# Narrower last chunk in eight groups, one projection a unit earlier, two groups' state sums in one product

## Chip, cores and metric

The kernel runs as one program on all 8 cores of a Trainium2 chip (two dies of four cores). The metric is the device time in microseconds of the slowest core, as the median of several runs. Each core works on its own batch row and 512-token block; the cores do not exchange data.

## The reference, cut to what matters

```python
x = x + layernorm(attn(layernorm(x)))        # x: 2 x 2048 x 256, 16 heads of 16 channels
x = x + layernorm(ffn(layernorm(x)))         # 256 -> 768 (silu gate * up) -> 256

# attn, per head:
y  = softmax(causal(q k^T / 4)) v            # v is the normed input itself
e  = v[1:] - y[:-1]                          # next value minus what attention gave
ka = sigmoid(0.02 * k2 / 4);  qa = -leaky_relu(-q[1:] / 4, 0.02)
y2 = tril(qa ka^T) e                         # linear attention: a running state sum(ka^T e)
out = (y + y2) @ W_proj
```

A core owns 512 query rows, but the linear part needs `e` of all earlier tokens, so it also computes the softmax attention of every earlier block of its batch row.

## The kernel before

**Stretches, groups, units.** The 2048 queries are cut into five stretches: three of 512 (the earlier blocks) and two of 256 (the core's own block in halves). In each stretch the 16 heads are four groups of four heads, so there are 20 groups, `q` = 0 to 19. A group is worked in units. In the 512-query stretches a unit is one chunk of 128 keys (the last unit holds two, of 256 and 128 queries); a group has 3, 7 or 11 units. In the 256-query stretches (groups 12 to 19) a unit holds two chunks of keys side by side, 256 columns each; a group has 7 or 8 units. Units are numbered through all groups: 0 to 11 are the first stretch, 12 to 39 the second, 40 to 83 the third, 84 to 143 the halves.

**What a unit does.** For each of two halves (two heads each): TensorE forms the scores (L1098), ScalarE takes their exponent (L607), GpSimd zeroes what lies above the diagonal where a chunk touches it (`affine_select`, L547). TensorE multiplies the probabilities of the unit two before with the values (L1115). There are two score buffers (one per half) and three probability buffers, so the scores of a half wait for the exponent of the same half of the unit before.

**Steps.** All other work is cut into named steps that `schedule()` puts behind a unit by hand; each engine runs through the same list in order. A step with a PSUM result takes the two `aux` banks in turn (`bank_of`), and waits until the step two places before has been read. The names that matter here:
- `S (n, s)`: projects block `n` to keys or queries (L1155); ScalarE rounds the result to half precision (L635), VectorE takes the remainder (L753), its maximum (L726) and, after `s` = 3, the products of the maxima (L764, L769).
- `B (n,)`: TensorE sums these products by head (L1250); VectorE turns them into a flag (L774 to L781). The flag of block 1 is read into a register by TensorE (`load_flag`) in unit 11, between the two halves of its scores, and by VectorE too.
- `T (q,)`: TensorE turns the attended values to token rows (L1255); VectorE divides (L840 to L848); GpSimd then forms `e` (L556).
- `G (q,)`: for groups of the 512-query stretches, the increment of the state: four products of `ka` and `e` over 128 tokens each in fp32 (L1264); VectorE adds them to the state (L854, L856). `M (q,)` is the same for the core's own groups.
- `Y (q,)`: state times `qa` (L1284), two fp32 products of 128 x 128 by 128 columns.

SP's queue issues all DMAs in an order written out by hand; the keys and queries of block 1 for groups 4 and 5 are its issues at L422 and L424, and the scores of unit 12 wait for them.

`e` holds two groups (even and odd `q`), each padded from 16 to 32 channels per head, with an even group's channels in the lower and an odd one's in the upper half.

Of the kernel before, what the change touches and what calls it, by code (L numbers as in the profile page):

```python
# [23 lines left out]
P = 128  # L24
# [6 lines left out]
HG = 4  # L31
# [13 lines left out]


NT = 3
ROWS = D * NT
# [53 lines left out]
def schedule():  # L102
# [15 lines left out]
    def add(q, places):  # L118
        steps.extend((FIRST[q] + u, name, args) for u, name, args in places)


    add(0, [(u, "F", (0, u)) for u in range(2)] + [(1 + i // 2, "R", (0, i)) for i in range(TPB)])
    add(0, [(3, "X", (1, 0)), (3, "X", (1, 1)), (4, "S", (1, 0)), (5, "S", (1, 1)), (7, "S", (1, 2)), (9, "S", (1, 3)), (10, "B", (1,))])
    q = NG
# [12 lines left out]
    for q in range(GROUPS):  # L137
        if q < NG:
            add(q + 1, [(3, "T", (q,)), (5, "G", (q,))])
        elif q < OWN_Q:  # L140
            add(q + 1, [(3, "T", (q,)), (6, "G", (q,))])
        else:
            a = UNITS[q] - (2 if q == OWN_Q else 4)
            add(q, [(a + c, "A", (q, c)) for c in range(CPH)])
            late = q >= OWN_Q + NG
            add(q + 1, [(2 + late, "T", (q,)), (4 + late, "M", (q,)), (5 + late, "y", (q,)), (6 + late, "Y", (q,))])
# [68 lines left out]
def layer(nc, t):  # L215
# [3 lines left out]
    with ExitStack() as ctx:  # L219
# [23 lines left out]
        y = sb("y_padded", [P, 2, TPB, HG, PAD], F32)  # L243
        e = sb("e_padded", [P, 2, TPB, HG, PAD], F32)
        run = sb("state", [P, NG, CG], F32)
# [96 lines left out]
        def chunks_of(q, u):  # L342

            if PACK[q] > 1:
                return [(k * LEN[q], PACK[q] * u + k) for k in range(PACK[q])]
            return [(0, u), (-2 * P, u + 1)] if u == UNITS[q] - 1 else [(0, u)]
# [18 lines left out]
        def step_up(engine, name, *args):  # L365

            engine.wait_ge(up[bank_of(name, *args)], use_of(name, *args))
# [14 lines left out]
        with nc.Block() as block:  # L382
# [137 lines left out]
            def _(pool):  # L520
# [28 lines left out]
                def next_minus_y(q):  # L549
                    k = LEN[q] // P  # L550
                    step_read(pool, "T", q)
                    pool.wait_ge(v_in[q % 2], 16 * (q // 2) + 16)
                    if q > 1:

                        step_up(pool, "G" if q - 2 < OWN_Q else "Y", q - 2)
                    nc.gpsimd.tensor_tensor(e[:, q % 2, 0:k, :, place(q)], vnext[:, q % 2, 0:k].rearrange("p i (j d) -> p i j d", d=D), y[:, q % 2, 0:k, :, place(q)], ALU.subtract).then_inc(e_ready, 1)  # L556
# [11 lines left out]

                for k, (tile, value) in enumerate(((va, 1.0), (e, 0.0), (y, 0.0), (mcols, 0.0), (gm, 0.0), (run, 0.0))):
                    at_least(pool, pads, k)  # L570
                    nc.gpsimd.memset(tile[:], value).then_inc(pads, 1)
# [24 lines left out]
            def _(act):  # L596
                exp_scale = act.alloc_register("exp_scale")

                def exp(q, u):
                    unit = FIRST[q] + u  # L600
                    t0, t1 = 0, PACK[q] * LEN[q]
                    if PACK[q] == 1:
                        t0 = min(at + first_query(q, chunk) for at, chunk in chunks_of(q, u))
                    for half in range(2):
                        act.wait_ge(scores_up, 2 * unit + half + 1)
                        at_least(act, pv_done, unit - PRING + 1)
                        nc.scalar.activation(pr[:, unit % PRING, half, :, t0:t1], s_ps[:, 2 * half:2 * half + 2, t0:t1], ACT.Exp, scale=exp_scale).then_inc(probs_ready, 1)  # L607
# [94 lines left out]
            def _(dve):  # L702
# [147 lines left out]
                def added(q):  # L850
                    g = q % NG
                    bank, done, use = taken("G", q)
                    if q < NG:
                        nc.vector.tensor_copy(run[half_of(q), g], bank[half_of(q), 0:CG]).then_inc(done, 1)  # L854
                    else:
                        nc.vector.tensor_tensor(run[half_of(q), g], run[half_of(q), g], bank[half_of(q), 0:CG], ALU.add).then_inc(done, 1)  # L856

# [230 lines left out]
            def _(pe):  # L1088
                def scores(q, u, half):
                    unit = FIRST[q] + u  # L1090

                    at_least(pe, probs_ready, 2 * unit + half - 1)
                    pair = q % NG * 2 + half
                    for at, chunk in chunks_of(q, u):
                        t0 = first_query(q, chunk) if PACK[q] == 1 else 0
                        for odd in range(2):
                            of = slice(odd * ROW_HALF, odd * ROW_HALF + KROWS)
                            last = nc.tensor.matmul(s_ps[:, 2 * half + odd, at + t0:at + LEN[q]], ks[of, pair, chunk * P:(chunk + 1) * P], qs[of, pair, OFF[q] + t0:OFF[q] + LEN[q]],  # L1098
                                                    start=True, stop=True)
                    last.then_inc(scores_up, 1)  # L1100
# [102 lines left out]
                def step(name, args):  # L1203
# [52 lines left out]
                    elif name in ("G", "M"):  # L1256
# [4 lines left out]

                        for r, chunks in enumerate([TPB] if name == "G" else range(1, CPH + (q < GROUPS - NG))):
                            for c in range(chunks):
# [190 lines left out]
```

## Time and profile before

| | us |
|---|---|
| median of 3 runs | 384.21 (384.17 to 385.65) |
| the profiled execution | 384.6 |
| its span on the slowest core (core 0) | 382.9 |
| spans of the eight cores | 379.5 to 382.9 |
| TensorE busy on core 0 | 354.5 (93%) |
| ScalarE busy on core 0 | 298.9 (78%) |

The profiled execution is 1.7 us longer than its span on the slowest core, and 0.4 us above the median. The chain that ended last runs over TensorE for 78% of the span and over ScalarE for 9%.

### The profile page before, as it was taken

Reading aid. Unit: us, or ns where it says so; the run is one execution under the profiler, and the core shown is the slowest. Engines: PE = TensorE matmul, PEld = TensorE weight load, DVE = VectorE, ACT = ScalarE, POOL = GpSimd, SP = SyncE. Lnnn points to the kernel's source line nnn. Section 1 sums busy time; section 2 is a strip of 40 time slices with the busy share of each in tenths; the row PEclk is TensorE's granted clock in tenths of the full one; section 3 lists DMA queues with packets and bytes.
Section 4 is the critical chain, followed back from the end, with each engine's and each line's share of the span. In section 5 each row is a group of like instructions: output and inputs, shape, how many; then the busy total and the mean of one; then the engine's idle time right before and its main releaser. Section 6 shows DMA issues by size and latency. Waiting matters only on the chain.

```text
span 382.9 us, 9027 instructions; the slowest of 8 cores (379.5 to 382.9 us)
## 1 busy us (share of the span) xinstructions
PE 354.5 (93%) x3544; PEld 150.9 (39%) x3544; DVE 160.2 (42%) x456; ACT 298.9 (78%) x346; POOL 88.7 (23%) x186
## 2 busy tenths in 40 slices
PE   6879989999999999999999999999999999997982
PEld 2434334433323322233222345445454555544461
DVE  4686546453525225462070122222125644442735
ACT  2479767888899998889999998989988897793040
POOL 7305450512222040020302232210200132202010
PEclk9999998999999999999999999999999999999988
DMA  7856787215321201352042625021000000000000
GB/s 178 133 174 163 205 205 162 73 44 130 98 50 41 84 0 43 84 137 58 0 161 53 168 56 175 15 43 50 2 9 3 9 3 9 2 29 2 1 0 32
DMA packets 35398, 27.56 MB, mean 72 GB/s; under 512 B 11129, under 2 KB 34426, under 8 KB 35346
## 3 DMA queue, kind: packets, MB, share of 16 engines
q1 hardware_dynamic: 35354, 26.96, 27.9%
q8 instruction: 30, 0.49, 0.5%
q14 instruction: 14, 0.11, 0.1%
HBM read 16.46 MB, written 10.49 MB: 70 GB/s over the span
## 4 chain that ended last, share of the span: by engine, by line
PE 78%; ACT 9%; issue 6%; DVE 6%; POOL 0%; DVEq 0%; ACTq 0%; POOLq 0%
PE o_ps L1115 30%; PE s_ps L1098 20%; ACT probs L607 7%; PE aux_ps L1155 6%; PE s_ps L1313 3%; PE aux_ps L1264 3%; PE aux_ps L1255 2%; PE aux_ps L1167 2%; PE aux_ps L1185 2%; PE aux_ps L1306 1%; PE s_ps L1185 1%; PE aux_ps L1175 1%; PE aux_ps L1178 1%; PE aux_ps L1284 1%; PE aux_ps L1241 1%
## 5 line engine op out<-in xcount | busy, mean ns | idle before, releaser
L607 ACT ACTIVATE probs<-s_ps 128x1024 f32<-128x1024 f32 (+1 forms) x288 | 272.4, 990 | 36.6 <-PE s_ps L1098 32.0
L1115 PE MATMUL o_ps<-probs,v_and_one 128*32 128x256 f32 (+3 forms) x1728 | 147.7, 444 | 0.4 <-POOL probs L547 0.4
L1098 PE MATMUL s_ps<-q_stack,k_stack 52*128 52x256 f16 (+3 forms) x864 | 109.6, 306 | 10.4 <-ACT probs L607 6.8
L1098 PEld LDWEIGHTS s_ps<-q_stack,k_stack 52*128 52x128 f16 x864 | 31.8, 93 | 122.3 <-ACT probs L607 63.5
L547 POOL TENSOR_SCALAR_AFFINE_SELECT probs<-probs 128x256 f32<-128x256 f32 x128 | 50.1, 409 | 120.4 <-ACT probs L607 120.3
L1115 PEld LDWEIGHTS o_ps<-probs,v_and_one 128*32 128x32 f32 x1728 | 41.5, 109 | 43.4 <-issue 28.1
L556 POOL TENSOR_TENSOR e_padded<-v_next,y_padded 128x256 f32<-128x256 f32 (+1 forms) x20 | 12.7, 633 | 122.7 <-DVE y_padded L848 119.5
L1155 PE MATMUL aux_ps<-xn_t_parts,w_parts 128*128 128x512 f16 x96 | 24.6, 381 | 1.3 <-DVE xn_t_parts L975 1.0
L833 DVE COPY o_t<-o_ps 128x512 f32<-128x512 f32 (+1 forms) x20 | 11.6, 582 | 23.6 <-PE o_ps L1115 23.4
L741 DVE TENSOR_SCALAR parts_sb<-aux_ps 128x512 f16<-128x512 f32 x10 | 6.9, 692 | 32.6 <-PE aux_ps L1155 23.8
L840 DVE TENSOR_SCALAR inv_sum<-aux_ps 128x16 f32<-128x16 f32 (+1 forms) x20 | 3.4, 171 | 34.7 <-PE aux_ps L1255 34.7
L753 DVE SCALAR_TENSOR_TENSOR parts_sb<-aux_ps,parts_sb 128x512 f16<-128x512 f32 x18 | 12.4, 689 | 9.6 <-ACT parts_sb L635 9.3
L1013 DVE SCALAR_TENSOR_TENSOR local_products<-aux_ps,qa_unscale,before 128x512 f32<-128x512 f32 x16 | 12.0, 748 | 10.3 <-PE aux_ps L1278 10.1
L1313 PE MATMUL s_ps<-probs 128*128 128x512 bf16 x38 | 11.0, 458 | 3.1 <-DVE probs L1039 3.1
L671 ACT CAST x1n_t_hi<-aux_ps 128x512 f16<-128x512 f32 x2 | 1.2, 586 | 15.7 <-PE aux_ps L1293 15.7
L1264 PE MATMUL aux_ps<-e_padded,ka_tokens 128*64 128x64 f32 x128 | 12.0, 234 | 1.3 <-issue 1.3
L1167 PE MATMUL aux_ps<-w_parts,xn_t_parts 128*128 128x256 f16 x96 | 12.9, 274 | 0.2 <-DVE w_parts L982 0.2
L1155 PEld LDWEIGHTS aux_ps<-xn_t_parts,w_parts 128*128 128x128 f16 x96 | 7.5, 97 | 12.4 <-issue 3.8
L1255 PE MATMUL aux_ps<-ident_f,o_t 128*128 128x128 f32 x64 | 11.2, 287 | 0.6 <-DVE o_t L833 0.6
L1264 PEld LDWEIGHTS aux_ps<-e_padded,ka_tokens 128*64 128x64 f32 x128 | 9.3, 141 | 5.5 <-issue 5.5
L567 POOL TENSOR_TENSOR half_hidden_lo<-w_int,ka_tokens 128x256 f16<-128x256 f32 x9 | 6.0, 670 | 21.5 <-ACT ka_tokens L614 21.0
L1167 PEld LDWEIGHTS aux_ps<-w_parts,xn_t_parts 128*128 128x128 f16 x96 | 8.3, 98 | 4.6 <-issue 3.8
(158 smaller groups left out, 307.2 us busy)
## 6 DMA issues: line engine op xcount, KB each, us to landing
parts_dram<-parts_sb SPq DMA_DIRECT2D x20, 256.0 KB, 2.6
k_stack<-parts_dram SPq DMA_DIRECT2D x14, 192.0 KB, 3.8
q_stack<-parts_dram SPq DMA_DIRECT2D x14, 192.0 KB, 4.3
parts_dram<-parts_sb SPq DMA_DIRECT2D x20, 128.0 KB, 3.4
x_block<-in_x SPq DMA_DIRECT2D x4, 512.0 KB, 6.3
xn_dram<-xn_block SPq DMA_DIRECT2D x4, 512.0 KB, 4.3
v_next<-xn_dram SPq DMA_DIRECT2D x12, 128.0 KB, 3.1
ka_stack<-parts_dram SPq DMA_DIRECT2D x4, 192.0 KB, 4.1
```

The lines of the kernel that those rows point to most:

```text
L547: nc.gpsimd.affine_select(tile, tile, [[0, 2], [1, P]], ALU.is_ge, fill=no_weight, base=0, channel_multiplier=-1).then_inc(masked, 1)
L556: nc.gpsimd.tensor_tensor(e[:, q % 2, 0:k, :, place(q)], vnext[:, q % 2, 0:k].rearrange("p i (j d) -> p i j d", d=D), y[:, q % 2, 0:k, :, ...
L607: nc.scalar.activation(pr[:, unit % PRING, half, :, t0:t1], s_ps[:, 2 * half:2 * half + 2, t0:t1], ACT.Exp, scale=exp_scale).then_inc(prob ...
L753: last = nc.vector.scalar_tensor_tensor(hi_lo[:, s, 1], src, scale, hi_lo[:, s, 0], ALU.mult, ALU.subtract).then_inc(lo_ready, 1)
L1013: nc.vector.scalar_tensor_tensor(am[:, q % 2, c], bank.rearrange("p (j t) -> p j t", j=HG), usc[:], before[:].unsqueeze(1).to_broadcast([P ...
L1098: last = nc.tensor.matmul(s_ps[:, 2 * half + odd, at + t0:at + LEN[q]], ks[of, pair, chunk * P:(chunk + 1) * P], qs[of, pair, OFF[q] + t0: ...
L1115: last = nc.tensor.matmul(o_ps[PAD * j:PAD * (j + 1), q % 2, t0:LEN[q]], va[:, chunk, v0:v0 + PAD], pr[:, unit % PRING, j // 2, j % 2, at ...
L1155: last = nc.tensor.matmul(bank, wparts[:, of_w, k, c0:c0 + P], xparts[:, k, of_x], start=(k == 0 and i == 0), stop=(k == KT - 1 and i == 2 ...
L1167: last = nc.tensor.matmul(out, xparts[:, k, of_x, tok], wparts[:, of_w, k, 0:C], start=(k == 0 and j == 0), stop=(k == KT - 1 and j == 2), ...
L1255: last = nc.tensor.transpose(bank[:, i * P:(i + 1) * P], ot[:, i * P:(i + 1) * P], idf[:])
L1264: last = nc.tensor.matmul(bank[half_of(q), r * CG:(r + 1) * CG], kan[:, n % 2, c0 + c, q % NG * CG:(q % NG + 1) * CG], e[:, q % 2, c, :, p ...
L1313: nc.tensor.matmul(s_ps[:, 1 + i % 3], pr[:, 0, 0, 0, 0:P].bitcast(BF16)[:, 0:P], pr[:, 0].rearrange("p a b t -> p (a b t)").bitcast(BF16) ...
```

## The change

Three edits. (1) In the 256-query groups the last unit's second chunk, which only the last 128 queries may see, is cut from 256 columns to 128: scores and exponent work on 384 columns per head instead of 512. (2) The projection `S (1, 3)` stands behind unit 8 instead of unit 9. (3) The step `G` of an even group is dropped; that of the odd group after it does both, with four products of 128 x 128 (two groups' `ka`) by 128 columns (both groups' `e`), of which VectorE uses the two diagonal blocks. `e` gets 16 more elements per half, so that one access pattern reaches the even group's lower and the odd group's upper channels.

```diff
+EPART = TPB * HG * PAD + D
-    add(0, [... (7, "S", (1, 2)), (9, "S", (1, 3)), (10, "B", (1,))])
+    add(0, [... (7, "S", (1, 2)), (8, "S", (1, 3)), (10, "B", (1,))])
-            add(q + 1, [(3, "T", (q,)), (5, "G", (q,))])
+            add(q + 1, [(3, "T", (q,))] + [(5, "G", (q,))] * (q % 2))
-            add(q + 1, [(3, "T", (q,)), (6, "G", (q,))])
+            add(q + 1, [(3, "T", (q,))] + [(6, "G", (q,))] * (q % 2))
-        e = sb("e_padded", [P, 2, TPB, HG, PAD], F32)
+        epair = sb("e_padded", [P, 2, EPART], F32)
+        e = eflat[:, 0:2 * (EPART - D)].rearrange("p (o i j d) -> p o i j d", o=2, j=HG, d=PAD)
...
-                return [(k * LEN[q], PACK[q] * u + k) for k in range(PACK[q])]
+                return [(k * (P if u == UNITS[q] - 1 else LEN[q]), PACK[q] * u + k) for k in range(PACK[q])]
...
# GpSimd, before it overwrites e of group q - 2
-                        step_up(pool, "G" if q - 2 < OWN_Q else "Y", q - 2)
+                        step_up(pool, "G" if q - 2 < OWN_Q else "Y", (q - 2) | 1 if q - 2 < OWN_Q else q - 2)
...
# ScalarE, exp(q, u)
-                    t0, t1 = 0, PACK[q] * LEN[q]
-                    if PACK[q] == 1:
-                        t0 = min(at + first_query(q, chunk) for at, chunk in chunks_of(q, u))
+                    t0 = min(at + first_query(q, chunk) for at, chunk in chunks_of(q, u))
+                    t1 = max(at + LEN[q] for at, chunk in chunks_of(q, u))
...
# VectorE, added(q)
+                    for p in (q - 1, q):
+                        sums = bank[half_of(p), p % 2 * CG:(p % 2 + 1) * CG]
+                        mine = run[half_of(p), p % NG]
+                        last = nc.vector.tensor_copy(mine, sums) if q < NG else nc.vector.tensor_tensor(mine, mine, sums, ALU.add)
...
# TensorE, scores and step G
-                        t0 = first_query(q, chunk) if PACK[q] == 1 else 0
+                        t0 = first_query(q, chunk)
...
+                        if name == "G":
+                            for c in range(TPB):
+                                both = epair[:, :, c * HG * PAD:(c + 1) * HG * PAD].rearrange("p o (j d) -> p o j d", d=PAD)[:, :, :, 0:D]
+                                last = nc.tensor.matmul(bank[:, 0:2 * CG], kan[:, n % 2, c, (q % NG - 1) * CG:(q % NG + 1) * CG], both,
+                                                        start=(c == 0), stop=(c == TPB - 1), skip_group_check=True)
```

## Rows read from the trace of the kernel before

**Rows 1.** Cores: span and mean granted clock of cores 0 and 7.

```profile
core 0: 382.9 us, clock 0.988
...
core 7: 382.0 us, clock 0.987
```

**Rows 2.** Windows 48 to 60 us of cores 0, 3, 7: busy per engine, PEclk.

```profile
48.00:60.00 12.00, 10.27 (x88) 4.25 (x87) 5.97 (x21) 7.41 (x9) 4.95 (x13) 0.86 0.71 176
...
48.00:60.00 12.00, 10.11 (x83) 4.05 (x76) 5.93 (x20) 7.17 (x9) 4.61 (x12) 0.80 0.77 179
...
48.00:60.00 12.00, 10.28 (x102) 4.86 (x101) 7.31 (x24) 8.70 (x10) 5.05 (x13) 1.00 0.88 188
```

**Rows 3.** Windows of core 7, near its start and near its end.

```profile
26.00:31.00 5.00, 4.85 (x28) 2.62 (x29) 4.62 (x20) 3.75 (x5) 1.17 (x3) 0.66 0.71 230
...
364.00:370.00 6.00, 5.01 (x31) 3.88 (x32) 1.57 (x4) 1.68 (x6) 0.65 (x1) 0.72 0.00 0
```

**Rows 4.** TensorE's timeline on core 7, units 8 to 12.

```profile
47.85 0.68 PE L1264 MATMUL aux_ps<-e_padded,ka_tokens 128*64 128x64 f32 x8
48.46 0.39 PE L1098 MATMUL s_ps<-q_stack,k_stack 52*128 52x512 f16 x2
...
49.88 1.47 PE L1155 MATMUL aux_ps<-xn_t_parts,w_parts 128*128 128x512 f16 x6
51.19 0.60 PE L1255 MATMUL aux_ps<-ident_f,o_t 128*128 128x128 f32 x4
...
52.78 0.34 PE L1098 MATMUL s_ps<-q_stack,k_stack 52*128 52x384 f16 x2
54.14 0.24 PE L1250 MATMUL aux_ps<-head_of_channel,peak_prod 128*1 128x8 f32 x4 [1.02 <-DVE peak_prod L769]
...
56.34 0.34 PE L1098 MATMUL s_ps<-q_stack,k_stack 52*128 52x256 f16 x4 [0.69 <-DVE flag L781]
...
57.22 0.39 PE L1098 MATMUL s_ps<-q_stack,k_stack 52*128 52x512 f16 x2
```

**Rows 5.** Tile q_stack on core 7, 46 to 56 us: issues, time to landing.

```profile
L424 SPq DMA_DIRECT2D q_stack<-parts_dram x2: 338/390/442, 49.5 to 49.9; - x2
...
DMA to landing us min/median/max: 4.4/4.7/5.0
```

**Rows 6.** Timeline of core 0 in the same stretch.

```profile
47.15 0.65 PE L1264 MATMUL aux_ps<-e_padded,ka_tokens 128*64 128x64 f32 x8 [0.75 <-issue]
...
56.87 0.61 PE L1098 MATMUL s_ps<-q_stack,k_stack 52*128 52x512 f16 x2
```

**Rows 7.** TensorE on core 0, step Y cut at 238.95 us, then whole.

```profile
238.68 0.49 PE L1284 MATMUL aux_ps<-qa_t,chunk_states_padded 128*128 128x128 f32 x2
...
238.68 0.71 PE L1284 MATMUL aux_ps<-qa_t,chunk_states_padded 128*128 128x128 f32 x4
```

**Rows 8.** Groups of instructions by form, core 0.

```profile
L607 ACT ACTIVATE probs<-s_ps 128x768 f32<-128x768 f32 x48 | 38.1, 814 | 7.1 <-PE s_ps L1098 6.3
...
L1284 PEld LDWEIGHTS aux_ps<-qa_t,chunk_states_padded 128*128 128x128 f32 x32 | 4.2, 190 | 1.7 <-issue 1.7
```

**Rows 9.** ScalarE on core 0 after G of groups 8 and 10.

```profile
159.07 2.10 ACT L607 ACTIVATE probs<-s_ps 128x1024 f32<-128x1024 f32 x2 [0.29 <-PE s_ps L1098]
...
205.08 10.65 ACT L607 ACTIVATE probs<-s_ps 128x1024 f32<-128x1024 f32 x12 [0.29 <-PE s_ps L1098]
```

**Rows 10.** Core 0: a last unit of 384 columns, one of 512, its exponent.

```profile
72.41 0.34 PE L1098 MATMUL s_ps<-q_stack,k_stack 52*128 52x256 f16 x4
...
237.03 0.39 PE L1098 MATMUL s_ps<-q_stack,k_stack 52*128 52x256 f16 x4
...
237.46 1.02 ACT L607 ACTIVATE probs<-s_ps 128x1024 f32<-128x1024 f32 x1 [0.52 <-PE s_ps L1098]
```

**Rows 11.** Core 0: the last exponent of the kernel and the values behind it.

```profile
346.04 1.02 ACT L607 ACTIVATE probs<-s_ps 128x1024 f32<-128x1024 f32 x1 [0.30 <-PE s_ps L1098]
...
348.05 0.86 PE L1115 MATMUL o_ps<-probs,v_and_one 128*32 128x256 f32 x16 [0.40 <-POOL probs L547]
```

More of the change, by code:

```diff
@@ L122, in schedule @@
     add(0, [(u, "F", (0, u)) for u in range(2)] + [(1 + i // 2, "R", (0, i)) for i in range(TPB)])
-    add(0, [(3, "X", (1, 0)), (3, "X", (1, 1)), (4, "S", (1, 0)), (5, "S", (1, 1)), (7, "S", (1, 2)), (9, "S", (1, 3)), (10, "B", (1,))])
+    add(0, [(3, "X", (1, 0)), (3, "X", (1, 1)), (4, "S", (1, 0)), (5, "S", (1, 1)), (7, "S", (1, 2)), (8, "S", (1, 3)), (10, "B", (1,))])
     q = NG
@@ L243, in layer @@
         y = sb("y_padded", [P, 2, TPB, HG, PAD], F32)
-        e = sb("e_padded", [P, 2, TPB, HG, PAD], F32)
+        epair = sb("e_padded", [P, 2, EPART], F32)
+        eflat = epair[:].rearrange("p o s -> p (o s)")
+        e = eflat[:, 0:2 * (EPART - D)].rearrange("p (o i j d) -> p o i j d", o=2, j=HG, d=PAD)
         run = sb("state", [P, NG, CG], F32)
@@ L567, in hidden_parts @@
                     nc.gpsimd.tensor_tensor(hl[:, m], h[:, m], hh[:, m], ALU.subtract).then_inc(hl_odd if m % 2 else hl_even, 1)
-                for k, (tile, value) in enumerate(((va, 1.0), (e, 0.0), (y, 0.0), (mcols, 0.0), (gm, 0.0), (run, 0.0))):
+                for k, (tile, value) in enumerate(((va, 1.0), (epair, 0.0), (y, 0.0), (mcols, 0.0), (gm, 0.0), (run, 0.0))):
                     at_least(pool, pads, k)
@@ L850, in added @@
                 def added(q):
-                    g = q % NG
                     bank, done, use = taken("G", q)
[L853 to L856, printed above, removed]
+                    for p in (q - 1, q):
+                        sums = bank[half_of(p), p % 2 * CG:(p % 2 + 1) * CG]
+                        mine = run[half_of(p), p % NG]
+                        last = nc.vector.tensor_copy(mine, sums) if q < NG else nc.vector.tensor_tensor(mine, mine, sums, ALU.add)
+                    last.then_inc(done, 1)
                 def chunk_states(q):
@@ L1260, in step @@
                         pe.wait_ge(kan_ready, TPB * n + TPB)
-                        for r, chunks in enumerate([TPB] if name == "G" else range(1, CPH + (q < GROUPS - NG))):
+                        if name == "G":
[3 more added lines that the diff above has]
+                                                        start=(c == 0), stop=(c == TPB - 1), skip_group_check=True)
+                        for r, chunks in enumerate([] if name == "G" else range(1, CPH + (q < GROUPS - NG))):
                             for c in range(chunks):
```

## The prediction

> **What bounds the kernel now.** I read the spans of the cores first: all lie between 379.5 and 382.9 us, and the time is that of the slowest, core 0, with core 7 close behind [rows 1]. So two things count: what every core does, and how often a core runs at the lower clock. The chain of waits then says TensorE: 78% of the span, 9% ScalarE. Between them the balance is fine. A full unit holds two exponents of about 1 us, and TensorE's scores and values take about as long, so whatever stands on TensorE beside them (a step) makes ScalarE wait, and a step taken away gives back its length only as long as ScalarE is waiting anyway.
>
> The windows by stage show where cores differ. In 48 to 60 us the granted clock is 0.86 on core 0, 0.80 on core 3 and 1.00 on core 7 [rows 2]: part of that stretch ran at 1.2 GHz instead of 2.4, and core 0 shows the same scores at 0.61 us [rows 6] that take 0.39 on core 7 [rows 4]. Ahead of this fall TensorE had stood idle several times. Core 7 had lower clocks elsewhere, at 26 to 31 and at 364 to 370 us, 0.66 and 0.72 [rows 3].
>
> Last I read TensorE's timeline between units 8 and 12, where it idles. On core 7 the bound's sum (L1250) waits 1.02 us for VectorE's products, and 0.69 us go by after the flag before the next scores [rows 4]. Core 0 waits 0.75 us more in front of the first state step [rows 6], because `e` of group 0 needs a late DMA.
>
> **The projection a unit sooner, and no state step for group 0.** I work this out on core 7, which has no lower clock here [rows 2] and no wait at that state step. Today: state step at 47.85, scores of unit 9 at 48.46, second scores of unit 10 at 52.78, that is 4.32 us with the projection in it (49.88 to 51.19, 1.31 us); the sum for the bound at 54.14, of which 1.02 was waiting, so 0.34 after the scores; 2.20 us from there over the flag to the second scores of unit 11 (56.34); scores of unit 12 at 57.22 [rows 4].
>
> Then: the projection starts at 47.85, where the state step stood. It ends in scores, not in a step, so I give it 1.40 rather than 1.31: unit 9 at 49.25. Without a projection it takes 4.32 - 1.31 = 3.01 to the second scores of unit 10: 52.26, and the sum could go at 52.60. VectorE's products followed the projection's start by at most 54.14 - 49.88 = 4.26: 52.11, so no wait is left. The flag chain keeps its 2.20: scores at 54.80. Then 0.27 of scores (0.88 between 56.34 and 57.22, less the state step's 0.61, which is 48.46 - 47.85), and the step of both groups, 1.08 by the next part. Unit 12 at 56.15 instead of 57.22: **1.07 us less**. Cover: the queries that unit 12 needs were issued by 49.9 and took at most 5.0, so they lie there at 54.9 [rows 5]. SP's queue keeps its order, and the projection's stores stand behind older issues anyhow. ScalarE's cast moves ahead of unit 9's exponents, VectorE's remainder, maximum and products ahead of `T` of group 1; both then run while TensorE works. If that cover fails the gain is 0; if the 0.69 after the flag goes too, 1.8.
>
> A core that had the lower clock in this stretch gains that too. On core 0 it is 12 x 0.14 = 1.7 us of work at the full rate that was lost, on core 3 12 x 0.20 = 2.4 [rows 2]. I take it that this fall goes: of the waits of 0.75, 1.0 and 0.7 only the last stays.
>
> **The step of two groups.** Today a step of eight half products of 64 columns takes 0.61 on TensorE [rows 4]. The new one is not in the trace. The nearest is step `Y`, the same shapes: two half products take 0.49, all four 0.71, so 0.11 for each further one [rows 7]. Eight take 0.71 + 4 x 0.11 = 1.15 of busy time; the old step is 0.68 busy and 0.61 from start to next start [rows 4], so 1.08. Bounds: 8 x 0.11 = 0.88 if only streaming counts, 2 x 0.71 = 1.42 if nothing is shared. I take 1.08 (it is the same shape).
>
> The Trainium skill, in "TensorE: Matmul & The Clock Gate", Part 3, The mechanism, says that a weight load overlaps running products only when it goes to other rows of the array, and its section on LDWEIGHTS makes a load of 128 columns 128/1.2 = 107 ns. By that rule the step would cost an estimated 8 x (107 + 107) ns = 1.7 us. The rows disagree: 0.11 per half product with loads of 190 ns [rows 7, 8], so here they do overlap.
>
> So an odd group's step grows by 0.47 and an even group's 0.61 goes. Beyond the first pair there are five pairs. Growth counts in full, since ScalarE waits behind each such step: 5 x 0.47 = 2.35. Removal counts in full where ScalarE goes on waiting for scores unit by unit, as after group 8 (0.29 again and again); that is so for groups 2, 4, 6, 8. After group 10 a run of 12 exponents without a wait follows, so only 0.29 comes back [rows 9]. Together 4 x 0.61 + 0.29 = 2.73: net **0.38 less**. Bounds: all five removals at 0.29 with 1.42 for the step: 2.6 more; all at 0.61 with 0.88: 1.7 less. VectorE does the same additions, two behind one wait. GpSimd's `e` of an even group now waits for the pair's step; masks queue behind it. That step comes one unit (first stretch) or more ahead of it, so I cost it at nothing; were it late, the values two units on would wait.
>
> **The narrower last chunk.** Scores of a half with 256 + 128 columns take 0.34, with 256 + 256 0.39 [rows 10]: 0.05 x 2 x 7 groups = 0.7. The exponent drops from 1.02 to 0.81 [rows 8, 10], but ScalarE waits 0.52 for scores at that unit [rows 10], so this counts only in the last group, where the masks and then the values wait for it [rows 11]: 0.2, and 0.1 of scores. Sum **1.0 less**. Bounds: 0.3 (the tail alone) and 8 x 2 x 0.21 = 3.4 if ScalarE set the pace throughout.
>
> **Sum.** Core 7: 382.0 - 1.07 - 0.38 - 1.0 = 379.6. Core 0: 382.9 - 1.07 - 0.38 - 1.0 - 1.7 = 378.8, without counting its 0.75. So core 7 becomes the slowest, 3.3 below today's span. The profiled execution took 384.6; 384.6 - 3.3 = **381.3**, 0.8% below the median of 384.21, which is 0.4 under that execution.
>
> **Rivals.**
> - *The pairing costs.* Removals return only 0.29, and the wide step takes 1.42: 2.6 more in place of 0.38 less, 384.3. With one of the two alone, 382.6 to 383. For it: the waits of 0.29 [rows 9]. Against: they recur through the stretch, and the shape is that of `Y`. No change or a little less than 0.5%. Chance 0.16.
> - *The lower clock stays* on some core in 48 to 60 us, since the 0.7 after the flag remains. Core 0: 382.9 - 2.45 = 380.5, time 382.2. Chance 0.12.
> - *The early gain is taken back*: `e` of group 0 is late on GpSimd as before, the masks behind it are late, and unit 7's values wait where the state step waited. Core 7 shows no such wait today, but DMA times vary. 381.3 + 1.07 = 382.4. Chance 0.08.
> - *The other side: weight loads lie bare.* If each half product of the wide step waits for its own load, it is 0.19 + 0.11 = 0.30, 2.4 a step. Six steps 1.32 dearer: 7.9 more, 389.2. It decides from 1.95 a step on ((3.3 + 1.9) / 6 above 1.08). For it: the loads are twice as wide. Against: rows 7 and 8 for the same shape. Chance 0.05.
>   By the skill's rule above, at 1.7 a step, it would be an estimated 385.1, no change; the trace speaks against it, and its chance is within this 0.05.
> - *Better still*: no core has both lower clocks that core 7 had, so core 0's 378.8 is the slowest: 380.5. Within the forecast's own range.
>
> **How the numbers follow.** Forecast 0.59, with 380.3 to 382.2 as its own range; the rivals as given. About 0.5% (1.9 us, so 382.3) is what a measurement of this kernel can tell from no change. Faster: the forecast and most of the clock rival, with a share of the taken-back gain: 0.73. Same: the pairing and the rest: 0.21. Slower: 0.06. The range must take in the clock, the lost early gain and a dearer step: 379.9 to 383.0.
>
> **What would show it.** On core 7, or any core at full clock: 8.3 us from the projection's start, behind unit 8, to the scores of unit 12, where it is 9.4 from the state step's start now; no wait at L1250, about 0.7 after the flag. A granted clock of 1.00 in 48 to 60 us on all cores. The wide step with eight half products at about 1.15 busy, and no step for even groups. Last-unit scores at 0.34, exponents of 0.81. Wrong would be: a wide step above 1.4, new waits of GpSimd's `e` or of values for masks at units 9 to 12, the queries of block 1 landing after unit 12 is due, or a fall of the clock at a place where there was none.

## The result: 1.2% less, and more than was forecast

The changed kernel takes 379.53 us (median of 4 executions, 378.60 to 380.56) against 384.28 of before beside it: ratio 0.9876, 95% interval 0.9845 to 0.9906. Twelve more executions, taken later (the fifth experiment), gave 380.84, 379.43 to 383.68, ratio 0.9899 [0.9865, 0.9932]. All 16 together have a median of 380.63. The forecast was 381.3 with 379.9 to 383.0: the direction was right, the first median lies 0.4 below the range and the later one inside it. (All medians and spans here are of executions left after those in which one half of the chip was disturbed are taken out.)

The profiled execution of after took 380.56. Its cores, to hold against [rows 1]:

```profile
core 0: 378.8 us, clock 0.992
core 1: 378.3 us, clock 0.992
core 2: 376.0 us, clock 0.996
...
core 6: 377.3 us, clock 0.992
core 7: 376.7 us, clock 0.996
```

The time is the slowest core's span plus 1.7 to 1.9 us in every kernel of this study. So the reader is to ask two things of a kernel: where its undisturbed cores end, and how far the slowest of eight lies above them. Before: 379 and 383. After: 376 and 377.8 (378.9 over all 16 executions). The lowest tenth of all core spans of a kernel (10% lie below it), given with each experiment, stands for the undisturbed end.

The windows 48 to 60 us of cores 0, 3 and 7, as in [rows 2]: the granted clock (third figure from the end) is 1.00 on all three, as on the other five.

```profile
48.00:60.00 12.00, 10.21 (x109) 5.00 (x102) 7.72 (x26) 8.42 (x11) 5.29 (x13) 1.00 0.86 197
...
48.00:60.00 12.00, 11.34 (x116) 5.31 (x112) 8.89 (x34) 9.62 (x12) 4.86 (x12) 1.00 0.98 202
...
48.00:60.00 12.00, 11.29 (x115) 5.44 (x114) 8.12 (x29) 9.38 (x11) 5.66 (x14) 1.00 0.88 195
```

A lower clock is left at two places: at 26 to 30 us on core 6 and at 361 to 366 on cores 0 and 1, but on no core at both, as core 7 had it [rows 3]. First core 6, then core 0:

```profile
26.00:30.00 4.00, 3.94 (x22) 1.89 (x19) 3.65 (x18) 2.70 (x4) 0.82 (x2) 0.57 0.76 227
...
361.00:366.00 5.00, 4.16 (x23) 3.11 (x24) 1.51 (x3) 1.06 (x3) 0.13 (x1) 0.66 0.00 0
```

TensorE's timeline from unit 8 to unit 12, core 7, which answers to [rows 4] (the lines are shifted by some: scores L1103, projection L1160, bound's sum L1255, step of two groups L1270):

```profile
46.62 1.47 PE L1160 MATMUL aux_ps<-xn_t_parts,w_parts 128*128 128x512 f16 x6
48.02 0.39 PE L1103 MATMUL s_ps<-q_stack,k_stack 52*128 52x512 f16 x2
...
51.35 0.24 PE L1255 MATMUL aux_ps<-head_of_channel,peak_prod 128*1 128x8 f32 x4
...
53.35 0.34 PE L1103 MATMUL s_ps<-q_stack,k_stack 52*128 52x256 f16 x4 [0.49 <-ACT probs L611]
53.63 1.16 PE L1270 MATMUL aux_ps<-e_padded,ka_tokens 128*128 128x128 f32 x8
55.01 0.39 PE L1103 MATMUL s_ps<-q_stack,k_stack 52*128 52x512 f16 x2 [0.22 <-issue]
```

8.39 us from the projection to unit 12, where 8.3 was forecast, and no wait at the sum. But core 2 of the same execution does it in 7.82:

```profile
46.18 1.47 PE L1160 MATMUL aux_ps<-xn_t_parts,w_parts 128*128 128x512 f16 x6
...
50.91 0.24 PE L1255 MATMUL aux_ps<-head_of_channel,peak_prod 128*1 128x8 f32 x4
...
52.64 0.34 PE L1103 MATMUL s_ps<-q_stack,k_stack 52*128 52x256 f16 x4 [0.22 <-ACT probs L611]
...
54.00 0.39 PE L1103 MATMUL s_ps<-q_stack,k_stack 52*128 52x512 f16 x2
```

From the bound's sum to the next scores it is 1.73 us here and 2.00 on core 7, not the 2.20 of before. The profile puts the waits in front of these scores (0.22 and 0.49) down to an exponent, because that came last of the signals it knows. But the exponent ended 1.38 us behind the end of the sum on all eight cores, while the scores began 1.48 to 2.27 behind it; what lies between is TensorE's load of the flag into a register (L1340), which the wait does not name. Core 2, then core 1, where the same scores waited 1.00 us (PEldq is the sequencer of TensorE's weight loads; the three figures are ns):

```profile
L1340 PEldq TENSOR_LOAD <-flag x1: 311/311/311, 52.0 to 52.0; - x1
...
L1340 PEldq TENSOR_LOAD <-flag x1: 1093/1093/1093, 51.5 to 51.5; - x1
```

Core 0 loses the gain again one step on: its unit 12 waits 1.57 us, because the queries were issued at 49.8 to 50.1 and landed up to 5.3 us later:

```profile
52.76 1.14 PE L1270 MATMUL aux_ps<-e_padded,ka_tokens 128*128 128x128 f32 x8
55.48 0.39 PE L1103 MATMUL s_ps<-q_stack,k_stack 52*128 52x512 f16 x2 [1.57 <-issue]
```

The groups by form on core 0 show the wide step's 48 half products with loads of 191 ns, and 64 exponents of 768 columns in place of 48 [rows 8]:

```profile
L1270 PE MATMUL aux_ps<-e_padded,ka_tokens 128*128 128x128 f32 x48 | 6.9, 287 | 0.0
L1270 PEld LDWEIGHTS aux_ps<-e_padded,ka_tokens 128*128 128x128 f32 x48 | 5.8, 191 | 1.1 <-issue 1.1
L611 ACT ACTIVATE probs<-s_ps 128x768 f32<-128x768 f32 x64 | 51.0, 814 | 11.7 <-PE s_ps L1103 11.1
```

### The profile page after: what moved, and what is told of

It reads as the page before. It is cut to its first block, busy times and chain, and to the rows that moved or that the text cites. A ratio compares the mean times of both kernels' runs of the same rounds, so it can differ in the third digit from the quotient of the medians.

```text
span 378.8 us, 8925 instructions; the slowest of 8 cores (375.9 to 378.8 us)
## 1 busy us (share of the span) xinstructions
PE 351.3 (93%) x3496; PEld 149.7 (40%) x3496; DVE 160.7 (42%) x456; ACT 294.4 (78%) x346; POOL 89.0 (23%) x186
## 4 chain that ended last, share of the span: by engine, by line
PE 76%; ACT 10%; issue 7%; DVE 5%; POOL 0%; ACTq 0%; DVEq 0%; POOLq 0%
PE o_ps L1120 29%; PE s_ps L1103 19%; ACT probs L611 8%; PE aux_ps L1160 6%; PE aux_ps L1172 3%; PE s_ps L1323 3%; PE aux_ps L1260 3%; PE aux_ps L1270 2%; PE aux_ps L1190 2%; PE aux_ps L1316 1%; PE s_ps L1190 1%; PE aux_ps L1180 1%; PE aux_ps L1183 1%; PE aux_ps L1294 1%; PE aux_ps L1288 1%
## 5 line engine op out<-in xcount | busy, mean ns | idle before, releaser
L611 ACT ACTIVATE probs<-s_ps 128x1024 f32<-128x1024 f32 (+1 forms) x288 | 268.1, 978 | 37.3 <-PE s_ps L1103 33.9
L1103 PE MATMUL s_ps<-q_stack,k_stack 52*128 52x256 f16 (+3 forms) x864 | 108.2, 303 | 11.8 <-ACT probs L611 7.0
L1103 PEld LDWEIGHTS s_ps<-q_stack,k_stack 52*128 52x128 f16 x864 | 31.8, 93 | 124.6 <-ACT probs L611 68.5
L1160 PE MATMUL aux_ps<-xn_t_parts,w_parts 128*128 128x512 f16 x96 | 24.6, 381 | 1.4 <-DVE xn_t_parts L980 1.1
L837 DVE COPY o_t<-o_ps 128x512 f32<-128x512 f32 (+1 forms) x20 | 11.6, 582 | 30.0 <-PE o_ps L1120 29.8
L1160 PEld LDWEIGHTS aux_ps<-xn_t_parts,w_parts 128*128 128x128 f16 x96 | 7.5, 97 | 12.4 <-issue 3.7
L639 ACT CAST parts_sb<-aux_ps 128x512 f16<-128x512 f32 x8 | 4.7, 586 | 6.1 <-PE aux_ps L1160 6.1
L730 DVE TENSOR_REDUCE peak<-parts_sb 128x1 f32<-128x512 f16 x12 | 8.2, 686 | 1.7
```

Source lines behind the costliest of these rows:

```text
L837: nc.vector.tensor_copy(ot[:, 0:LEN[q]], o_ps[:, q % 2, 0:LEN[q]]).then_inc(o_read, 1)
L1160: last = nc.tensor.matmul(bank, wparts[:, of_w, k, c0:c0 + P], xparts[:, k, of_x], start=(k == 0 and i == 0), stop=(k == KT - 1 and i == 2 ...
```

## The experiments

Theory: each edit has a price of its own, the same on every core; the rest of the difference is how many cores lose time to a lower clock or a late transfer, of which the slowest of eight collects the most. Rival: the edits are worth more (or less) than forecast on every core.

To read them I measure four stretches on each core, by the start of scores: first scores to unit 12, unit 12 to unit 84 (the two longer 512-query stretches), unit 84 to the last scores (the halves), and from there to the end. For cores with no lower clock and no late transfer, us:

| kernel | to unit 12 | 12 to 84 | 84 to the last scores | behind |
|---|---|---|---|---|
| before | 30.0 | 152.41 | 135.23 | 35.7 |
| trim alone (e1) | 29.8 | 152.41 | 134.43 | 35.2 to 35.5 |
| move alone (e2) | 28.2 to 28.4 | 152.41 | 135.23 | 35.75 |
| pairing alone (e3) | 29.6 | 151.52 | 135.78 | 35.5 to 35.7 |
| after without the move (e11) | 29.6 | 151.52 | 134.98 | 35.2 |
| after | 28.2 | 151.52 | 134.98 | 35.2 to 35.6 |

The 30.0 of before is that of its cores 4 and 5, and each of these still lost 0.2 to 0.3 us in units 8 to 12. Cores with nothing late need 29.8 (e1, and seven cores of e12). Against that the price of the move is 1.4 to 1.5 us and that of the pairing 0.2 up to unit 12.

**e1, the trim alone.**

```diff
-                return [(k * LEN[q], PACK[q] * u + k) for k in range(PACK[q])]
+                return [(k * (P if u == UNITS[q] - 1 else LEN[q]), PACK[q] * u + k) for k in range(PACK[q])]
```
(and the bounds of exponent and scores that follow from it)

> The kernel before with the trimmed last chunk alone. Theory (each edit keeps its own price, the rest of the difference is the clock): scores of unit 12 stay where they were (56.2 us on an undisturbed core), units 12 to the end get 0.7 us shorter and the tail 0.3: an undisturbed core ends near 378.5 instead of 379.5; falls of the clock in 48 to 60 us are still there on several cores, so the slowest core stays near 382 and the time near 383.3. Rival (the trim is worth more than it was given, and is what the forecast was short of): undisturbed cores end below 378.0 and the time is under 382.5.

Measured: 383.66 us, ratio 0.9962 [0.9932, 0.9992]; lowest tenth of the core spans 378.3 (before, beside it: 379.0), slowest core 381.9 in the median (383.0). Three of eight cores have the lower clock in 48 to 60 us, as four had in before. By stretch it gave 0.8 us in units 84 and up and 0.2 to 0.5 behind them, near the forecast's 0.7 and 0.3; it is not what the forecast was short of.

**e2, the move alone.**

```diff
-(9, "S", (1, 3))
+(8, "S", (1, 3))
```

> The kernel before with the projection of the second block's last rows one unit sooner, alone; group 0 keeps its state step. Theory: the wait at the bound's sum goes, scores of unit 12 about 1.0 us sooner on undisturbed cores (55.2), all later stretches as before; the granted clock is 1.00 in 48 to 60 us on nearly all cores, so the slowest core gains more than 1.0: the time falls by 1.5 to 3 us, to 381 to 382.7. Rival (the lower clock there has nothing to do with this wait): the falls stay and the time falls by 1.0 or less.

Measured: 381.85 us, ratio 0.9921 [0.9897, 0.9945]; lowest tenth 377.9, slowest 380.1. Granted clock 1.00 in 48 to 60 us on all eight cores. On five cores unit 12 came at 28.2 to 28.4 us, 1.4 to 1.5 sooner than on a core with nothing late, not 1.0: the first sign that this step was forecast too small. Seven of eight cores had the late fall of the clock in this profile, which keeps the time from being lower still.

**e3, the pairing alone.**

```diff
-            add(q + 1, [(3, "T", (q,)), (5, "G", (q,))])
+            add(q + 1, [(3, "T", (q,))] + [(5, "G", (q,))] * (q % 2))
```
(and the wide step, its buffer and its waits)

> The kernel before with one state step for two groups, alone. Theory: unit 12 by 0.1 to 0.3 us sooner (step of group 0 gone, wider step at unit 11), the four pairs after it net 0.2 us less, in all 0.3 to 0.6 on undisturbed cores; falls of the clock in 48 to 60 us stay on most cores, as the wait of 1 us for the bound's products stays; time 383.3 to 384. Rival (the pairing takes the early waits away, not the move): clock 1.00 in 48 to 60 us on all cores and the time under 382.5. Other rival (the pairing costs): 384.3 or more.

Measured: 384.51 us, ratio 0.9996 [0.9981, 1.0011]. By stretch 0.2 less (0.4 against cores 4 and 5 of before), 0.9 less, 0.55 more: some 0.55 us on an undisturbed core, and the lowest tenth is 0.4 lower (378.6). But three of eight cores have the lower clock in 48 to 60 us, and the slowest core stays at 382.8. An edit that gains half a microsecond on a quiet core and leaves the spread alone could not be seen in the time here. The first rival falls. The time is in the range that the other rival named (384.3 or more) and not in the theory's; only the stretches speak against that rival.

**e4, six products more in the tail of the kernel after.**

```diff
+                        if name == "N":
+                            for i in range(6):
+                                nc.tensor.matmul(s_ps[:, i % 4], wg[:, 0, 0:P], wg[:, 0, 0:BLK], start=True, stop=True)
```

> The kernel after with six products of 128x512 more behind the transposes of the last half's normed rows (step N in the tail), where TensorE idles 1.5 us; their sums are never read. Theory (what is left between executions is the lower clock that some cores get behind this idle stretch): no core shows a lower clock in 356 to 370 us, slowest core at most 377.3 in every execution, time 377.9 to 378.9 in every one instead of 378.6 or 380.4. Rival (the late fall has another cause, or the products delay the hidden sums): cores at 378 and above remain, or all cores end later; time 379 to 380.6.

Measured: 379.35 us, ratio 0.9865 [0.9839, 0.9890]. No core shows a lower clock in 358 to 369 us, and all need 35.2 to 35.5 us behind the last scores; so the idle stretch ahead of the late fall has a part in it (the count over all profiles is at the end). The time missed the forecast and lies where the rival put it, since executions with a core at 378.6 stayed: other delays were left. It is 0.2 lower than the first four executions of after (379.53) and 1.5 lower than the twelve of e5, so these times do not settle what the filling is worth.

**e5, the kernel after once more**, unchanged.

> The kernel after once more, beside the next three. Theory: the slowest core's span is the undisturbed one (about 375.8) plus what that core draws of three delays: a lower clock near 26 us (1.1 us), the wait for the second block's queries at unit 12 (0 to 1.6), a lower clock in 358 to 368 us (1.4 to 1.9); so the time lies between 378.5 and 381 with a median near 379.6. Rival (the first four executions were lucky): a median above 380.2.

Measured: 380.84 us; lowest tenth 376.1, slowest core 379.1 in the median, 382.0 at worst. The undisturbed end is that of the first four executions (375.8); the slowest core is 1.3 higher. So the rival's number came: as far as these spans show it, the first four drew well.

**e6, the normalisation put back between sum and bound.** The transposes of group 1's output, and with them VectorE's work on it, one unit later, right ahead of the bound's sum:

```diff
-    add(0, [... (8, "S", (1, 3)), (10, "B", (1,))])
+    add(0, [... (8, "S", (1, 3))])
...
-            add(q + 1, [(3, "T", (q,))] + [(5, "G", (q,))] * (q % 2))
+            add(q + 1, [(3 + (q == 1), "T", (q,))] + [(5, "G", (q,))] * (q % 2))
...
+    add(0, [(10, "B", (1,))])
```

> The kernel after with the transposes of group 1's output and VectorE's normalisation of it (0.17 + 0.25 + 0.42 us) one unit later, ahead of the bound's sum, so that VectorE has them between the products and the bound, as it had before the change. Theory (the chain from the bound's sum over the flag to the next scores was 2.2 us because VectorE was busy with this normalisation when the sum came, and fell to 1.73 because it now is not): the chain is 2.2 to 2.4 again with a wait of 0.5 to 0.8 us for the flag, and unit 12 comes 0.5 to 0.7 later on undisturbed cores (28.8 after the first scores instead of 28.2). Rival (the chain is as long as VectorE's own three operations and the load of the flag, whatever is beside them): unit 12 within 0.15 of the kernel after.

Measured: 380.56 us, lowest tenth 376.6 (after: 376.1). On the quietest cores unit 12 came 29.3 us after the first scores, 1.1 later, and the profile names the flag again. One core of eight has the lower clock in 48 to 60 us. TensorE on core 0, then VectorE there:

```profile
50.65 0.24 PE L1256 MATMUL aux_ps<-head_of_channel,peak_prod 128*1 128x8 f32 x4
...
53.20 0.34 PE L1104 MATMUL s_ps<-q_stack,k_stack 52*128 52x256 f16 x4 [1.04 <-DVE flag L786]
```

```profile
50.76 0.17 DVE L845 TENSOR_SCALAR inv_sum<-aux_ps 128x16 f32<-128x16 f32 x1 [0.98 <-PE aux_ps L1261]
50.97 0.25 DVE L847 RECIPROCAL inv_sum<-inv_sum 128x16 f32<-128x16 f32 x1
51.25 0.42 DVE L853 TENSOR_TENSOR y_padded<-aux_ps,inv_sum 128x256 f32<-128x256 f32 x1
51.59 0.15 DVE L779 TENSOR_REDUCE bound<-aux_ps 1x1 f32<-1x16 f32 x1
```

The sum ends at 50.9, but VectorE reduces it at 51.59, behind the three operations of the normalisation. The chain is 2.55 us, 0.82 longer than in after; the sum itself comes 0.25 later. On all eight cores the reduction begins 0.70 us behind the end of the sum, where it was 0.04 in after and 0.36 in before. The theory holds; its size was put too low (0.5 to 0.7 expected), since more of the normalisation stands behind the sum here than in before.

**e7, TensorE's two idle stretches filled** (five products ahead of the first flag's load, six in the tail):

```diff
+                for i in range(5):
+                    nc.tensor.matmul(o_ps[:, i % 2], pr[:, 0, 0, 0, 0:P].bitcast(BF16)[:, 0:P],
+                                     pr[:, 0].rearrange("p a b t -> p (a b t)").bitcast(BF16)[:, 0:BLK], start=True, stop=True)
```

> The kernel after with the six products in the tail as in the run before, and five products of 128x512 ahead of the first flag's load, where TensorE idles 2 us before the first scores; their sums are never read. Theory: no lower clock at 26 to 31 us and none in 358 to 368 on any core; first scores at the same time; only the wait for queries is left, so the slowest core is at 376 to 377.4, the time 377.8 to 379.1, median near 378.4. Rival (the five products delay the flag's load): every core begins 0.5 to 1 us later and nothing is gained.

Measured: 379.17 us, ratio 0.9847 [0.9798, 0.9896]; lowest tenth 375.2. Both falls are gone on all eight cores and the start is not later. The time is just above what was expected. In the profiled execution (380.11) one core reads 0.86 in 48 to 60 us and is the slowest. GpSimd, then TensorE on that core 3:

```profile
47.40 0.72 POOL L561 TENSOR_TENSOR e_padded<-v_next,y_padded 128x256 f32<-128x256 f32 x1 [5.25 <-DMA v_next<-xn_dram]
```

```profile
48.99 0.85 PE L1120 MATMUL o_ps<-probs,v_and_one 128*32 128x384 f32 x8 [1.80 <-POOL probs L552]
49.77 0.39 PE L1103 MATMUL s_ps<-q_stack,k_stack 52*128 52x512 f16 x2
50.09 0.86 PE L1260 MATMUL aux_ps<-ident_f,o_t 128*128 128x128 f32 x4
```

The rows for group 0 came late, GpSimd stood 5.25 us in front of `e`, the masks behind it were late, and the values waited 1.80 us; then the transposes take 0.86 where they took 0.60. This is the forecast's rival "the early gain is taken back", with the lower clock on top, on one core of eight.

**e8, the projection's weights loaded later.** Eight issues of SyncE, 3.6 us of its queue, moved from before the second block's store to behind its last stack.

```diff
-                for j in range(HG):
-                    for odd in range(2):
-                        to = j * PAD + odd * D
-                        sp.dma_start(wp[to:to + D], t["w_proj"].rearrange("(g o j d) c -> j o d g c", o=2, j=HG, d=D)[j, odd]).then_inc(wp_in, 16)
...
                     if n + 1 < OWN:
                         stack(n + 1, 3)
+                    if n == 0:
+                        for j in range(HG):
+                            for odd in range(2):
+                                to = j * PAD + odd * D
+                                sp.dma_start(wp[to:to + D], t["w_proj"].rearrange("(g o j d) c -> j o d g c", o=2, j=HG, d=D)[j, odd]).then_inc(wp_in, 16)
```

> The kernel after with the eight loads of the projection's weights (3.6 us of SyncE's queue, 33 to 36 us) moved behind the second block's last stack of the first round. Theory (the stacks of the second block's queries are late because the store of the normed rows and the loads of the next rows stand behind these loads): the queries are issued 2 us sooner or more, no core waits at unit 12 for them, the spread between cores from the first scores to unit 12 (28.2 to 29.9 us in the kernel after) falls to cores with and without a lower clock near 26 us; slowest core 0.3 to 0.8 less, time 378.5 to 379.3. Rival (these loads come to stand in the way of others, or the wait is set by the transfers and not by the queue): no gain, 379.5 or more.

Measured: 378.75 us, ratio 0.9844 [0.9796, 0.9893]; slowest core 377.0. SyncE on core 0 in the kernel after, then in this one:

```profile
32.80 3.58 SPq L481 DMA_DIRECT2D w_proj_padded<-in_w_proj  x8
...
43.21 1.52 SPq L448 DMA_DIRECT2D v_next<-xn_dram  x2
...
49.78 0.79 SPq L429 DMA_DIRECT2D q_stack<-parts_dram  x2
```

```profile
38.40 0.91 SPq L448 DMA_DIRECT2D v_next<-xn_dram  x2
...
44.47 0.79 SPq L429 DMA_DIRECT2D q_stack<-parts_dram  x2
```

On core 0, the latest one of after, rows and queries leave 5 us sooner; over the eight cores the queries leave 2 us sooner in the mean (46.5 against 48.6). No core waits for them at unit 12, and the seven cores without the early lower clock need 28.2 to 28.8 us to unit 12 (28.2 to 29.8 in after). The time is inside the theory's range and 2.1 us below that of after beside it (e5).

**e9, all three additions**, the diffs of e4, e7 and e8 together.

> The kernel after with all three additions of the runs before: the projection's weights loaded later, five products ahead of the first flag, six in the tail. Theory (what is left between the cores of the kernel after is the late rows and queries of the second block and the two lower clocks): no core is left with any of them; the cores differ by their first scores alone (25.0 to 26.5 us), spans 375.0 to 376.8, slowest core 376.6, time 378.0 to 378.6 in nearly every execution. Rival (the additions take from each other, or another delay comes up): executions above 379.5 remain.

Measured: 378.23 us (378.02 to 378.52), ratio 0.9829 [0.9788, 0.9870]. No lower clock at any of the three places on any core, spans 374.9 to 376.6. It is the best of the kernels here, and its executions hardly differ.

**e10, the wait of before filled.**

```diff
                         n, = args
+                        for i in range(4 * (n == 1)):
+                            nc.tensor.matmul(bank, wparts[:, 0, 0, 0:P], xparts[:, 0, 0], start=True, stop=True)
                         pe.wait_ge(bound_chain, 2 * n + 1)
```

> The kernel before with four products of 128x512 into the bound's own sum, ahead of its wait of 1 us for VectorE; the bound overwrites them. The wait itself stays as long. Theory (the lower clock in 48 to 60 us comes behind TensorE's idle time there, beside what the waits themselves cost): undisturbed cores end where they did (379.0 to 379.5), but far fewer cores show a lower clock in 48 to 60 us, so the median over cores falls from 380.7 to about 379.7, the slowest core by about 1 us, the time to 383 to 384. Rival (the lower clock has another cause there): the same share of cores falls, the time is that of before, 384.6.

Measured: 383.49 us, ratio 0.9963 [0.9934, 0.9992]; lowest tenth 378.9 as in before, median of the core spans 379.75 against 380.0, slowest core 381.8 against 383.0. No core has a lower clock in 48 to 60 us. Core 3, which had 0.80 [rows 2]:

```profile
48.00:60.00 12.00, 11.21 (x114) 5.03 (x106) 7.05 (x25) 8.53 (x10) 4.71 (x13) 1.00 0.87 195
```

Products that nobody reads, in a wait that stays, are worth as much time as the trim. That tells the clock from the wait, though the median over cores moved less than was expected.

**e11, the kernel after without the move** (the diff of e2 the other way).

> The kernel after with the projection of the second block's last rows where it was, at unit 9: the other two edits alone. Theory: from the first scores to unit 12 about 29.6 us on undisturbed cores, as with the pairing alone (28.2 in the kernel after), the stretches behind it as in the kernel after; lower clocks in 48 to 60 us are back on about half the cores; time 383 to 384. Rival (the edits lean on each other, and without the move the wide step of unit 11 comes to wait or to stand in the way): 30.0 us or more to unit 12, time 384.5 or more.

Measured: 383.13 us, ratio 0.9955 [0.9931, 0.9980]. All eight cores have both waits of before again; on core 5 they are 1.03 and 0.71, with 2.23 us from the sum to the scores:

```profile
52.29 0.24 PE L1255 MATMUL aux_ps<-head_of_channel,peak_prod 128*1 128x8 f32 x4 [1.03 <-DVE peak_prod L773]
...
54.52 0.34 PE L1103 MATMUL s_ps<-q_stack,k_stack 52*128 52x256 f16 x4 [0.71 <-DVE flag L785]
```

Only one core of eight fell in 48 to 60 us, where half were expected. Leaving the move out costs 2.3 us against the median of e5 and 3.6 against that of the first four executions.

**e12, the edit of e8 on the kernel before.**

> The kernel before with the loads of the projection's weights behind the second block's last stack, as in the run of the kernel after with this edit (378.75). Theory: the rows of group 0 and the queries are no longer late, but the waits for the bound and the flag are, so a lower clock in 48 to 60 us stays on a third of the cores or more: time 383 to 384.3, undisturbed cores at 379; the whole change with this queue is worth 4.5 to 5.5 us, as without it. Rival (the falls before came from the late rows, not from the bound): falls in 48 to 60 us go, time 381.5 or less.

Measured: 383.36 us, ratio 0.9965 [0.9941, 0.9989]. One core of eight fell in 48 to 60 us, fewer than expected, while both waits are still there on all eight. That the late rows had a part in the falls of before is not shown by this: e11, with the old queue and both waits, had one of eight too. What it does show is the price of the late rows themselves. No core waits in front of the first state step (0.24 to 1.53 us on four cores in before), and seven cores, at the full clock up to there, need 29.8 to 29.9 us to unit 12; in e10, with the old queue, seven cores at the full clock need 30.1 to 31.5. From here to e8, the same change with the better queue, it is 4.6 us.

## Why the prediction was right or wrong

**The wide step: right.** 1.14 to 1.16 us busy (forecast 1.15), 1.09 from its start to the next scores on core 2 (52.91 to 54.00; forecast 1.08). The 1.7 us that the forecast worked out from the Trainium skill's rule on weight loads ("TensorE: Matmul & The Clock Gate", Part 3, The mechanism) did not come about: eight loads of 191 ns would fill 1.53 us one behind the other, and the whole step took 1.09, so they lie beside the products.

**What the pairing gives back: right.** Units 12 to 83 got 0.9 us shorter (by the forecast's terms 2.73 - 4 x 0.47 = 0.85), and the step after group 11, which lies behind unit 84, cost 0.55 (0.47): net 0.35, forecast 0.38.

**The trim: right within 0.3.** Units 84 and up got 0.25 us shorter, which is 0.80 less for the trim and 0.55 more for the pairing; with 0.2 to 0.5 behind the last scores (e1) the trim is worth 1.0 to 1.3, forecast 1.0.

**The early stretch: the step that failed.** "The flag chain keeps its 2.20." It did not: on core 2, where nothing else is late, it took 1.73. The other terms of that sum came out there: 4.73 us from the projection to the bound's sum (forecast 52.60 - 47.85 = 4.75), 1.36 from the scores behind the flag to unit 12 (0.27 + 1.08 = 1.35). So unit 12 came 1.55 us sooner and not 1.07 (7.82 after the projection, 9.37 after the state step in before), and the 0.48 between them is the chain's 0.47.

What the chain lost lies on VectorE. In before VectorE reached the products so late that the normalisation of group 1's output was still going on when the sum was there. VectorE on core 7 before, then on core 2 after:

```profile
53.83 0.16 DVE L769 TENSOR_TENSOR peak_prod<-peak_so_far 128x2 f32<-128x2 f32 x1
53.91 0.17 DVE L840 TENSOR_SCALAR inv_sum<-aux_ps 128x16 f32<-128x16 f32 x1
54.11 0.25 DVE L842 RECIPROCAL inv_sum<-inv_sum 128x16 f32<-128x16 f32 x1
54.40 0.42 DVE L848 TENSOR_TENSOR y_padded<-aux_ps,inv_sum 128x256 f32<-128x256 f32 x1
54.74 0.15 DVE L774 TENSOR_REDUCE bound<-aux_ps 1x1 f32<-1x16 f32 x1
...
55.17 0.48 DVE L781 TENSOR_TENSOR flag<-bound,flag 1x1 int32<-1x1 f32 x1
```

```profile
50.69 0.42 DVE L852 TENSOR_TENSOR y_padded<-aux_ps,inv_sum 128x256 f32<-128x256 f32 x1
51.20 0.16 DVE L778 TENSOR_REDUCE bound<-aux_ps 1x1 f32<-1x16 f32 x1
...
51.63 0.31 DVE L785 TENSOR_TENSOR flag<-bound,flag 1x1 int32<-1x1 f32 x1
```

In before the sum ended at 54.38, was read at 54.74, and the flag stood at 55.65, 1.27 behind it. On core 2 the sum ended at 51.15, just behind the normalisation, was read at 51.20, and the flag stood at 51.94, 0.79 behind it. Of these 0.48 us 0.31 are the earlier reading, and 0.17 are the last operation, which took 0.31 instead of 0.48; why is not shown. The rest of the chain stayed: the scores come 0.69 to 0.70 us behind the flag in both. So the wait for the flag became shorter and did not go. The forecast saw only the wait in front of the sum in VectorE's lateness; e6 puts the three operations back behind the sum and gets the long chain back. For this edit, then, the experiments' rival holds: it is worth 0.5 us more on a quiet core than was forecast. Most of the rest of the miss is the spread, which the next parts take up.

The move also brought a delay that the forecast did not have. TensorE's load of the flag took 0.31 us on all eight cores in before. In after it took 0.31 on cores 0, 2 and 5 and 0.54 to 1.09 on the other five, whose chain is 1.98 to 2.52. What holds it up stays open.

**The cover held on some cores only.** The queries' landing at 54.9 covered a unit 12 due at 56.15, but not one due at 54: core 0 waits 1.57 us, core 1 0.49, core 7 0.22. The prediction had named that as a sign of being wrong. That core 7 gave nearly the forecast's number (8.39 for 8.3) is luck: a longer load of the flag and the wait for the queries stand there in place of the longer chain.

**The lower clock.** That it goes from 48 to 60 us held on all 16 cores of the two profiles of after. Over all profiles it is there on 12 of 40 cores in the kernels with both waits (before, e1, e3, e11, e12), on 1 of 56 in those with the move and the short chain (after, e2, e4, e5, e7, e8, e9), and on 0 of 8 in e10, where the first wait was filled. So the move takes it away; that it does so by the idle time, and not by another effect of the move, rests on e10 alone: eight cores, and a time 0.4% lower.

"So core 7 becomes the slowest" failed: which core draws the early or the late fall differs from execution to execution, and in the four executions of after none came to 379. The forecast carried one profile's draw over to the next. In the later twelve the slowest core was at 379.1 in the median, near the forecast's 379.6. Take the chain's 0.48 from 381.3 and 380.8 is left, near the 380.84 of the later twelve and the 380.63 of all 16. That is worked out after the fact, and it does not mean that the slowest cores got there by the forecast's path: core 0 of the profiled execution had lost the early gain to the queries and then drew the late fall. That the first four came out 1.1 below the median of all 16 looks like luck of the draw. What makes a core draw one of the falls, beside the idle stretch ahead of it, stays open.

Of the rivals, the pairing's cost and bare loads fell, "the lower clock stays" fell, "the early gain is taken back" was seen on single cores (e7), and "better still" has the number of the profiled execution (380.56 for 380.5) and its condition, as no core had both falls. But the number is luck: the rival's 378.8 for core 0 held neither the wait for the queries nor the late fall that made up core 0's 378.8 in that execution.

## What to carry to other kernels

On eight cores the time is the slowest core's, so an edit is worth its price on a quiet core plus what it does to the spread: the pairing's half microsecond could not be seen in the time, the move's 1.5 us became about 3, and products that nobody reads gained 1.4. When an engine's lateness causes one wait, look at what else stands in its queue between there and the next wait of the same chain: moving its input took the first wait away and shortened the second. When a profile names a signal that ended well before the work began, look for what else stood between, here a register load. When work comes sooner, ask of each transfer that covered it when it was issued and what stands ahead of it in its queue.

## What the hardware showed that was not expected

- A lower clock followed idle stretches of TensorE on some cores only. Ahead of the first scores (2.1 us idle on core 6 of after) it was seen at 24 to 32 us on 15 of 96 cores in profiles without the five products and on 0 of 16 with them, too few to be sure. In the tail (1.5 us idle) it was seen at 358 to 369 us on 30 of 88 cores without the six products and on 0 of 24 with them.
- The late fall costs 1.3 to 1.7 us behind the last scores (35.2 to 35.6 without it and 36.9 with it in after), the early one about 1.3 (core 6 of after: 21.4 us from its first scores to the second scores of unit 8, 20.1 on core 0).
- How many cores draw the late fall differs between profiles: seven of eight in e2, four in before, one in the second profile of after.
- The scores came 0.69 us or more behind the writing of the flag in every profile, and TensorE's load of it, 0.31 us at the least, took up to 1.09 in after.
